# The residual product of a graph layer computed head by head on two halves of the TensorE array

### Which function is being tuned?

```python
h  = layernorm(x)                                   # 50000 x 768
hv = h.reshape(n, 12, 64)
agg = segment_sum(alpha * einsum('nhd,od->nho', hv, W)[src], dst)
res = einsum('nhd,od->nho', hv, W_res)              # W_res is 64 x 64, one for all heads
x = x + relu((agg + res).reshape(n, 768))
x = x + ffn(layernorm(x))                           # 768 -> 96 -> 768, gelu; six class rows apart
```

### What was edited?

Three things move together. The residual product is formed per head: in place of one matmul over 128 rows with a moving operand of 128 columns there are two, each over 64 rows (the lower or the upper half) with 64 moving columns. The two halves write two different PSUM banks, 384 columns each, in place of 512 and 256. The host lays `x_cols` out anew, so that heads 0 to 5 lie on the lower 64 rows and heads 6 to 11 on the upper. VectorE's two instructions read and write the same 768 elements through views of two times 384.

```diff
+        def halves(a):
+            return a.rearrange("p (a f) -> p a f", a=HC)
+        res_ps = ps[:, 2:2 + HC, 0:NC * DH]
...
                         for i in range(NC):
-                            last = nc.tensor.matmul(pair(1)[:, i * P:(i + 1) * P], xt_ring[:, g, i * P:(i + 1) * P],
-                                                    wr_bd[:], start=True, stop=True)
+                            for a in range(HC):
+                                rows = slice(a * DH, (a + 1) * DH)
+                                last = nc.tensor.matmul(ps[:, 2 + a, i * DH:(i + 1) * DH],
+                                                        xt_ring[rows, g, i * P:(i + 1) * P],
+                                                        wr_bd[rows, rows], start=True, stop=True)
                         last.then_inc(s_res, 1)
...
-                        V.scalar_tensor_tensor(pair(1), pair(1), r_n[:, w, k:k + 1], g_ring[:, g, :],
+                        V.scalar_tensor_tensor(res_ps, res_ps, r_n[:, w, k:k + 1], halves(g_ring[:, g, :]),
                                                ALU.mult, ALU.add).then_inc(s_z1, 1)
...
-                        V.scalar_tensor_tensor(y_ring[:, v, :], pair(1), 0.0, x_ring[:, v, :], ALU.max, ALU.add,
+                        V.scalar_tensor_tensor(halves(y_ring[:, v, :]), res_ps, 0.0, halves(x_ring[:, v, :]),
+                                               ALU.max, ALU.add,
                                                accum_out=s_st[:, w4, k:k + 1]).then_inc(s_y, 1)
...
-        "x_cols": rows(x, NP, 0).reshape(NT // PAIR, P, PAIR, NC, P).transpose(0, 2, 4, 3, 1).reshape(NT, P, D),
+        "x_cols": rows(x, NP, 0).reshape(NT // PAIR, P, PAIR, HC, NC, DH).transpose(0, 2, 3, 5, 4, 1).reshape(NT, P, D),
```

### Where does the old version spend its time?

How to read it: one execution, slowest core, us unless ns; L and a number is a source line. 1 busy time by engine, 2 the same in 40 slices (tenths; PEclk the granted TensorE clock), 3 DMA queues, 4 the chain that set the end, 5 groups by cost and what they waited for, 6 DMA issues and landing times.

```text
span 3066.8 us, 73511 instructions
## 1 busy us (share of the span) xinstructions
PE 2885.7 (94%) x22476; PEld 2660.8 (87%) x22476; DVE 2489.3 (81%) x5800; ACT 1855.2 (60%) x3188; POOL 2111.5 (69%) x1999
## 2 busy tenths in 40 slices
PE   2899999999999994699999999999999999999998
PEld 2888888888888873699999999999999999999996
DVE  4699999999999965588888887788887888878883
ACT  1666666666666641566666666676666666666662
POOL 6666666666666500688878787787877878778782
PEclk9999999999999996799999999999999999999998
DMA  7898888888877624699988888888888888788873
GB/s 173 173 212 222 216 218 218 217 216 219 217 216 216 196 83 154 215 327 318 311 295 304 296 301 278 282 296 286 295 291 275 296 276 299 270 273 294 273 256 120
DMA packets 246687, 758.71 MB, mean 247 GB/s; under 512 B 78899, under 2 KB 81203, under 8 KB 246291
## 3 DMA queue, kind: packets, MB, share of 16 engines
q1 hardware_dynamic: 176644, 545.08, 50.4%
q0 software_dynamic: 69312, 209.33, 28.9%
q10 hardware_dynamic: 432, 0.62, 0.1%
HBM read 623.04 MB, written 232.17 MB: 279 GB/s over the span
## 4 chain that ended last, share of the span: by engine, by line
PE 35%; DMA 6%; issue 5%; DVE 3%; POOL 3%; POOLq 0%; DVEq 0%; ACT 0%; ACTq 0%
PE ps L830 11%; PE ps L809 10%; PE ps L821 8%; DMA arena<-agg_scratch,nrow 6%; PE ps L696 5%; DVE ps L1134 2%; POOL arena L538 1%; POOL arena L558 1%; POOL r_n L566 1%; PE ps L851 1%; DVE bn L1162 0%; POOL arena L550 0%; PE ps L839 0%; DVE arena L1139 0%; DVE arena L1123 0%
## 5 line engine op out<-in xcount | busy, mean ns | idle before, releaser
L645 ACT ACTIVATE arena<-ps 128x768 f32<-128x768 f32 x392 | 317.9, 811 | 523.1 <-PE ps L696 522.3
L830 PE MATMUL ps<-wr_bd,arena 128*128 128x128 f32 x4704 | 600.7, 278 | 31.5 <-DVE arena L1139 30.2
L830 PEld LDWEIGHTS ps<-wr_bd,arena 128*128 128x128 f32 x4704 | 564.9, 193 | 39.9 <-issue 31.2
L809 PE MATMUL ps<-arena,w_sb 128*96 128x128 f32 x4704 | 585.8, 275 | 0.0
L809 PEld LDWEIGHTS ps<-arena,w_sb 128*96 128x96 f32 x4704 | 543.4, 165 | 0.0
L696 PE MATMUL ps<-ident,arena 128*128 128x128 f32 x3528 | 490.5, 276 | 42.7 <-issue 30.6
L1134 DVE SCALAR_TENSOR_TENSOR ps<-ps,r_n,arena 128x768 f32<-128x768 f32 x392 | 401.6, 1025 | 148.8 <-DMA arena<-agg_scratch,nrow 83.8
L558 POOL DMA_INDIRECT arena<-agg_scratch,nrow x392 | 439.5, 1121 | 78.6 <-issue 73.5
L1123 DVE TENSOR_TENSOR arena<-arena,ps 128x768 f32<-128x768 f32 x392 | 366.3, 934 | 154.5 <-PE ps L821 99.4
L696 PEld LDWEIGHTS ps<-ident,arena 128*128 128x128 f32 x3528 | 405.2, 142 | 79.8 <-issue 74.8
L538 POOL TENSOR_SCALAR arena<-csr_neg,mv,r_n 128x768 f32<-128x768 f32 x392 | 385.7, 984 | 52.7 <-POOL r_n L566 43.0
(11 more groups left out here) (196 smaller groups left out, 5375.5 us busy)
## 6 DMA issues: line engine op xcount, KB each, us to landing
arena<-in_x SPq DMA_DIRECT2D x196, 768.0 KB, 6.3
arena<-in_x_cols SPq DMA_DIRECT2D x392, 384.0 KB, 4.5
out<-arena SPq DMA_DIRECT2D x195, 768.0 KB, 5.5
agg_scratch<-arena SPq DMA_DIRECT2D x196, 384.0 KB, 5.9
arena<-in_x,e_slot POOLq DMA_INDIRECT x392, 6.0
arena<-agg_scratch,nrow POOLq DMA_INDIRECT x392
row_scratch<-e_slot POOLq DMA_INDIRECT x196
nrow<-row_scratch SPq DMA_DIRECT2D x196, 1.0 KB, 7.5
```

What stands on the lines that cost most here:

```text
L809: last = nc.tensor.matmul(ps[0:HID, bank, v * P:(v + 1) * P], w1_sb[:, i, :], t2[:, v, i * P:(i + 1) * P], start=(i == 0), stop=(i == NC - 1))
L830: last = nc.tensor.matmul(pair(1)[:, i * P:(i + 1) * P], xt_ring[:, g, i * P:(i + 1) * P], wr_bd[:], start=True, stop=True)
```

### What were the times without the change?

| | |
|---|---|
| median of 3 runs | 3074.42 us (3070.87 to 3078.58) |
| the profiled execution, its own time | 3068.63 us |
| its span in the trace | 3066.8 us |
| TensorE matmul busy | 2885.7 us (94%) |
| TensorE weight load busy | 2660.8 us (87%) |
| VectorE / GpSimd / ScalarE busy | 2489.3 (81%) / 2111.5 (69%) / 1855.2 us (60%) |
| granted TensorE clock, mean | 0.973 |

### What was predicted before the run?

TensorE was taken to bound the node pass, with weight loads limiting the residual product. Profiled 3068.6 + 0 + 0 + 98 = 3166.6 us, as a median 3172 us, 3.2% slower; range 3100 to 3790 us.

### Faster or slower?

Slower: a run takes 3.6% more time than it did.

The changed kernel takes 3182.23 us in the median of 8 runs (3177.63 to 3189.47), the kernel before 3071.54 us in 8 runs beside it: a ratio of 1.0364, with a 95% interval of 1.0349 to 1.0379. It is 111 us slower. The forecast was 3172 us.

What follows compares the result with a forecast made beforehand.

Steps and rivals of the forecast that it cites:

- Term 1: Residual product: cutting moving columns from 128 to 64 gains 0, at most 31 us in all, kept for the range.
- Term 2: Residual product: 24 weight loads instead of 12 cost 0 if the halves load abreast, up to 525 us if serial.
- rival A: Residual product: the two halves' loads run one after the other, 525 us more, 3697 us in all; chance 0.27.
- Term 3: Node pass: going from full array to half and back once per tile costs 0.25 us, 98 us in all.
- Term 4: VectorE: its two instructions through the new views keep their times; cost 0, hidden by 0.64 us of slack a tile.
- term 5: Loads and layout: the DMA of x_cols brings the same bytes, and PSUM banks 2 and 3 serve as before; 0.
- Rival C: Residual product: 64-row loads cost half or moving columns bind, 0.67 us a tile, 2909 us in all; chance 0.12.
- forecast case: Whole kernel: halves load abreast and only the change of array height costs, 3172 us as a median; chance 0.43.

Runs made afterwards that it cites:

- full height: Against the changed kernel: the same twelve matmuls of 64 moving columns, each over all 128 rows, no half-array product; 3558.80 us, ratio 1.1600 to the kernel before.
- lower half first: Against the changed kernel: the same twelve half-array matmuls, the six of the lower half before the six of the upper; 3650.62 us, ratio 1.1906 to the kernel before.
- runs with two blocks, together and apart: Against the changed kernel: only two of six 128-feature groups on halves, adjacent at the end (3166.46 us) or separated by two full-height groups (3297.32 us).
- two whole blocks and four in quarters: Against the changed kernel: two 128-feature groups at full height, then four as matmuls of 64 rows, 64 stationary and 64 moving columns; 3044.86 us, ratio 0.9928.
- all six in quarters: Against the changed kernel: each half-array matmul split again by nodes, to 64 stationary columns, after one empty instruction; 3091.83 us, ratio 1.0081 to the kernel before.

### Why was the prediction right or wrong?

**What bounds the kernel: right.** TensorE's own sequence did, before and after, and nearly all of the added time arrived: of 0.30 us x 392 = 118, 110 in the pass and 111 between the medians. Where the other 7 or 8 went was not found.

**Term 1, fewer moving columns, 0: right.** At full height with 64 columns the matmuls start 0.112 us apart, as with 128. The 0.007 us that the prediction read from the earlier trace rows, and the 31 us of its range, are no faster pair: there too the starts lie 0.112 us apart, apart from the first two, which are 0.028 apart.

**Term 2, twice as many loads at no cost: right, for the stated reason.** The loads of the two halves start together. It rested on no row before; the 0 was a choice between 0 and 1.34 us. Of the runs that take the reason away, full height prices it at 1.30 us a tile, and lower half first at 0.94 over the changed kernel (5.59 against 4.65), as some pairs at the border still ran abreast. So program order alone separates the forecast from rival A. Rival A's total of 3697 us was near the 3651 measured, but in part by luck: its tile of 5.94 us was 0.35 too long, and the lower clock, which it did not foresee, made up for much of that. The Trainium skill, "TensorE: Matmul & The Clock Gate", section The mechanism, says that a load overlaps matmuls on the way where the row groups differ and that matmuls keep their order. With lower, upper, lower, upper the trace agrees on the loads (0.11 us apart in twos). With all lower first it does not agree on the order: the upper half's first matmul started ahead of the lower half's last three, and the measurement decides.

**Term 3, the change of height, 0.25 us: right in kind, too small in size.** It measured 0.30 us in the timeline. The prediction took all of the join's 0.51 us at half clock to go by the clock. 0.30 is between 0.25 and 0.51: if a trip to 12 rows and one to 64 are the same, which no run compares, some 0.09 us of it did not halve. That is 0.05 us x 392 = 20 us of the sum. The runs with two blocks, together and apart, show that it is this term and nothing that goes with the number of matmuls.

**Term 4, VectorE, and term 5: right.** The run with views alone is at 0.9998.

**The sum** was 98 us; 111 were measured. With the term at its measured size it would have been 118. The forecast came 7 us closer than its mis-sized term, because not all of the 118 arrived; that is luck.

**Rival C** had the right size for another kernel. Both of its mechanisms, a load that costs half over 64 rows and a pair bound by moving columns, are wrong here; twelve rounds in about its 0.67 us came once the stationary columns were halved too (0.86 us with the trip's gaps), and with four of six blocks that made a faster kernel.

**The range** of 3100 to 3790 (its own sum gives 3799 at the upper end) was wide because one term between 0 and 525 us could not be read from the trace. The forecast case's own range, 3141 to 3274, held the result.

### What carries over to other kernels?

Ask which operand sets the pace of a load and matmul pair before cutting the other one: with 128 stationary columns the load did, so halving the moving columns over half the rows bought nothing, and cutting to quarters did. Each trip from full height to parts and back costs a fixed 0.3 us here, so gather the small matmuls into one burst, alternate the halves within it, and see that the burst saves more than the trip costs. With very short matmuls, count instructions per us as well: two whole blocks and four in quarters made a faster kernel (3045 us) than all six in quarters (3092 us), though its tile was longer. Multiply a tile's gain by the number of tiles, and where the total falls short of it look at the waits and at the granted clock.

### What was not expected of the hardware?

- Four quarters load and multiply abreast, though two of them share the same rows: 48 products started in twelve rounds of four, 0.058 us a round.
- A stream of short matmuls stood still again and again at 36 load and matmul records per us (47 stops, 67 us), and not at 28 or 31.
- With all matmuls of the lower half ahead of those of the upper, the upper half's first started before the last three of the lower half, ahead of program order, in 381 of 391 bursts.
- With one half of the array in use at a time for most of the residual product, the granted clock was 0.94 over the pass; with the same number of loads at full height it was 1.00.
